# Routing rebuilt: normalized rows modulated by ScalarE, transposed back, and counted by products, with gate products of 128 columns

**Trace summary.** How to read it: one execution, slowest core, us unless ns; L and a number is a source line. 1 busy time by engine, 2 the same in 40 slices (tenths; PEclk the granted TensorE clock), 3 DMA queues, 4 the chain that set the end, 5 groups by cost and what they waited for, 6 DMA issues and landing times. The chain is left out here.

```text
span 650.2 us, 15247 instructions
## 1 busy us (share of the span) xinstructions
PE 566.0 (87%) x4093; PEld 360.7 (55%) x4094; DVE 493.9 (76%) x1532; ACT 392.2 (60%) x734; POOL 310.8 (48%) x531
## 2 busy tenths in 40 slices
PE   5676899999999999999998887799999999999910
PEld 3443444444434444434435644588888888888810
DVE  8997888888888888888836778787666666666627
ACT  3681677767677776657685476455555555555524
POOL 3000644656666564535462000566777777666410
PEclk9995999999999999999999898999999999999965
DMA  7283476524443333323121900111111111111159
GB/s 211 97 258 133 134 254 205 151 81 135 132 133 112 116 120 91 101 84 116 59 70 53 276 1 1 34 50 45 46 45 44 44 44 48 44 45 47 33 152 249
DMA packets 69945, 66.56 MB, mean 102 GB/s; under 512 B 9464, under 2 KB 59144, under 8 KB 69880
## 3 DMA queue, kind: packets, MB, share of 16 engines
q1 hardware_dynamic: 64608, 55.93, 28.1%
q0 software_dynamic: 4576, 9.38, 5.0%
q10 hardware_dynamic: 712, 0.66, 0.3%
HBM read 35.58 MB, written 30.21 MB: 101 GB/s over the span
## 5 line engine op out<-in xcount | busy, mean ns | idle before, releaser
L550 DVE CUSTOM_DVE_ANT_0 b_unused<-b_max_ps,above 128x512 bf16<-128x512 f32 (+2 forms) x384 | 182.1, 510 | 29.3 <-PE b_max_ps L608 20.6
L725 ACT ACTIVATE b_probs<-b_ab_ps 128x1024 f32<-128x1024 f32 x128 | 130.4, 1020 | 64.8 <-PE b_ab_ps L632 64.5
L772 POOL TENSOR_SCALAR_AFFINE_SELECT b_probs<-b_probs 128x256 f32<-128x256 f32 (+1 forms) x320 | 106.7, 361 | 110.4 <-ACT b_probs L725 102.5
L608 PE MATMUL b_max_ps<-k_own,q_pack 128*128 128x512 bf16 (+3 forms) x512 | 126.5, 311 | 17.8 <-DVE b_row_max L550 11.8
L608 PEld LDWEIGHTS b_max_ps<-k_own,q_pack 128*128 128x128 bf16 x512 | 43.1, 98 | 106.8 <-DVE b_row_max L550 83.5
L662 PE MATMUL b_o_ps<-b_probs,v_aug 128*32 128x512 f32 (+3 forms) x1024 | 94.8, 444 | 1.3 <-POOL b_probs L772 0.8
L1335 POOL DMA_INDIRECT y_rows<-d_y,dst x71 | 70.2, 988 | 46.1 <-DVE d_y L1511 39.2
L1497 DVE TENSOR_TENSOR d_g<-d_silu,d_ps 128x512 f32<-128x512 f32 x71 | 48.8, 687 | 42.4 <-ACT d_silu L1442 28.3
L1329 POOL DMA_INDIRECT h_ring<-h_rows,src x70 | 69.0, 986 | 23.0 <-issue 18.0
L632 PE MATMUL b_ab_ps<-q_pack,k_own 128*128 128x512 bf16 (+2 forms) x384 | 76.4, 308 | 0.1
L1448 ACT ACTIVATE d_g_hi<-d_ps 128x512 fp32r<-128x512 f32 x71 | 42.4, 598 | 39.4 <-PE d_ps L1380 39.4
(11 more groups left out here) (222 smaller groups left out, 1008.3 us busy)
## 6 DMA issues: line engine op xcount, KB each, us to landing
sums<-out_T SPq DMA_DIRECT2D x32, 256.0 KB, 2.1
q_pack<-q_rows SPq DMA_DIRECT2D x64, 98.0 KB
k_rows<-pieces SPq DMA_DIRECT2D x24, 256.0 KB, 3.1
q_rows<-pieces SPq DMA_DIRECT2D x24, 256.0 KB, 3.2
k_own<-k_rows SPq DMA_DIRECT2D x64, 96.0 KB
b_raw<-in_w_T SPq DMA_DIRECT2D x16, 256.0 KB, 3.7
x<-in_x SPq DMA_DIRECT2D x4, 512.0 KB, 4.7
scratch<-sums SPq DMA_DIRECT2D x8, 256.0 KB, 3.4
```

The source lines that it names most:

```text
L550: last = nc.vector.tensor_tensor_reduce(unused[:, at, c:c + n], max_ps[at][:, c:c + n], above[:, L - n:L], 1.0, -LOWEST, ALU.add, ALU.max, ...
L608: last = nc.tensor.matmul(bank[:, c:c + 128 * (i + 1)], q_pack[:, gv, j // 2, i * 128:(i + 1) * 128], k_own[:, gv, j, 0:128 * (i + 1)], st ...
L725: nc.scalar.activation(probs[:, g % 2, j // 2, 1024 * (j % 2):1024 * (j % 2 + 1)], ab_ps[:, 1024 * (j % 2):1024 * (j % 2 + 1)], ACT.Exp, s ...
L772: nc.gpsimd.affine_select(out=p, in_=p, pattern=pattern, compare_op=ALU.is_ge, fill=0.0, base=0, channel_multiplier=-1).then_inc(masked, 1)
```

**Timings so far.**

| what | value |
| --- | --- |
| time, median of three runs | 651.51 us (651.28 to 653.06) |
| profiled execution: time, span | 652.01 us, 650.2 us |
| TensorE busy | 566.0 us (87%) |
| VectorE busy | 493.9 us (76%) |
| ScalarE busy | 392.2 us (60%) |
| GpSimd busy | 310.8 us (48%) |
| first VectorE instruction of routing | 347.25 us |
| first TensorE instruction of the expert phase | 408.93 us |

**Task.**

```python
# x (8, 512, 128); mod = silu(c) @ wmod gives six vectors of 128 per batch
h = layernorm(x) * (1 + ca) + sa
x = x + ga * attention(h)                 # 16 heads of 8, causal
h = layernorm(x) * (1 + cb) + sb
logits = h @ gate_w.T                     # 4096 tokens, 8 experts
weights, selected = phi_routing(logits)   # two experts per token
out = zeros
for e in range(8):
    g = silu(h @ w1[e].T) * (h @ w3[e].T)          # 512 wide
    out = out + wte[:, e:e+1] * (g @ w2[e].T)
x = x + gb * out
```

**Patch.** The sums of the last batch are read from DRAM with each denominator already eight times, VectorE divides, and the trip of the reciprocals through DRAM is left out. The normalized rows are transposed unmodulated, and ScalarE multiplies and adds while it copies them out of PSUM. Rows for the later gathers are made by transposing the modulated columns back. The gate product takes 128 columns, the 8 of the gate and 120 of the constants behind them, and 8 are copied out. Selection runs in two halves of 16 tiles. Counts over tiles come from matrix products with a 0/1 matrix in place of five scan additions, and the filler products of TensorE are distributed anew.

```diff
+        slot_ps, proj_ps, back_ps, trans_ps, gate_ps, inv_ps = ps[0], ps[1], ps[2:4], ps[4:6], ps[6:8], ps[1]
+        total_ps = trans_ps[0]
...
+        gate_wide = consts[:, CONSTS["gate_T"][0]:CONSTS["gate_T"][0] + 128]
...
                 sp.wait_ge(keep["sums_out"][par], 16 * (NB * G // 2))
-            sp.dma_start(den[:], heads[:, DK, :].rearrange("h (e n) -> h e n", e=DK)).then_inc(den_in, 16)
+            sp.dma_start(den, heads[:, DK:2 * DK, :]).then_inc(pv_in, 16)
             sp.dma_start(pv, heads[:, 0:DK, :]).then_inc(pv_in, 16)
-            sp.wait_ge(den_done, 1)
-            sp.dma_start(recips[H * LAST:H * NB, :].rearrange("h (e n) -> h e n", e=DK), den[:]).then_inc(recip_out, 16)
-            sp.wait_ge(recip_out, 16)
-            sp.dma_start(recip, recips[H * LAST:H * NB, None, :].broadcast_to([H, DK, L])).then_inc(pv_in, 16)
...
         def _(act):
-            def copy_hT(b):
+            def modulate(b):
                 act.wait_ge(trans_done, b + 1)
-                if b >= 2:
-                    act.wait_ge(gate_done, b - 1)
-                nc.scalar.activation(hT[:, b % 2, :], bank_of(b)[:], ACT.Copy).then_inc(hT_done, 1)
+                nc.scalar.activation(hT[:, b, :], trans_ps[b % 2][:], ACT.Identity,
+                                     bias=mod[:, SB_, b:b + 1], scale=mod[:, CB, b:b + 1]).then_inc(hT_done, 1)

             def copy_logits(b):
                 act.wait_ge(gate_done, b + 1)
-                nc.scalar.activation(logits[:, TB * b:TB * (b + 1), :].rearrange("p t e -> p (t e)"),
-                                     gate_ps[b % 2][:, 0:TB * E], ACT.Copy).then_inc(logits_done, 1)
+                nc.scalar.activation(logits[:, TB * b:TB * (b + 1), :], gate_ps[b % 2][:].rearrange("p (t c) -> p t c", c=128)[:, :, 0:E],
+                                     ACT.Copy).then_inc(logits_done, 1)
...
-                if b >= 2:
-                    act.wait_ge(scaled, b - 1)
                 for t in range(TB):
                     at = TB * b + t
-                    last = nc.scalar.activation(norm[:, b % 2, t, :], x1[:, at, :], ACT.Identity,
+                    last = nc.scalar.activation(h[:, at, :], x1[:, at, :], ACT.Identity,
                                                 bias=shift[:, at:at + 1], scale=root[:, at:at + 1])
-                last.then_inc(norm_done, 1)
             square_root(0, slice(0, TB * LAST))
             normalize(0)
+            normalize(2)
             for b in range(NB):
-                if b % 2 == 0 and b + 2 < NB:
-                    normalize(b + 2)
-                copy_hT(b)
+                modulate(b)
+                if b in (1, 3):
+                    normalize(b + 3)
                 if b:
                     copy_logits(b - 1)
                 if b == 4:
                     square_root(1, LAST_TILES)
+                if b == 6:
+                    nc.scalar.activation(number_wide, number[:, :, None].broadcast_to([128, 128, 16]), ACT.Copy).then_inc(wide_done, 1)
             copy_logits(NB - 1)
-            nc.scalar.activation(number_wide, number[:, :, None].broadcast_to([128, 128, 16]), ACT.Copy).then_inc(wide_done, 1)
+            for b in range(NB):
+                act.wait_ge(back_done, b + 1)
+                nc.scalar.activation(h_all[:, L * b:L * (b + 1)], back_ps[b % 2][:], ACT.Copy).then_inc(h_done, 1)
             nc.scalar.activation(place_wide, number[:, 1:2 * NT + 1, None].broadcast_to([128, 2 * NT, NSP]), ACT.Copy).then_inc(wide_done, 1)
-            act.wait_ge(raw_in, 16 * len(w2))
-            for w in w2:
-                nc.scalar.activation(w[:, :, 0:D], w[:, :, D:2 * D].bitcast(F32), ACT.Copy).then_inc(hi_done, 1)
-            act.wait_ge(gate_parts_done, 1)
-            for i in range(2):
-                nc.scalar.activation(parts[:, 4 * i:4 * i + 4, :].rearrange("p b c -> p (b c)"), across_ps[2 + i][:], ACT.Copy)
-
...
+            act.wait_ge(raw_in, 16 * len(w2))
+            for w in w2:
+                nc.scalar.activation(w[:, :, 0:D], w[:, :, D:2 * D].bitcast(F32), ACT.Copy).then_inc(hi_done, 1)
+            act.wait_ge(gate_parts_done, 1)
+            for i in range(2):
+                nc.scalar.activation(parts[:, 4 * i:4 * i + 4, :].rearrange("p b c -> p (b c)"), back_ps[i][:], ACT.Copy)
...
-            for a in (*scan, *base, ones):
-                last = nc.gpsimd.memset(a[:], 1.0 if a is ones else 0.0)
+            nc.gpsimd.memset(ones[:], 1.0).then_inc(zeroed, 1)
+            for a in (*base, full, chosen):
+                nc.gpsimd.memset(a[:], 0 if a is full else 0.0)
+            pool.wait_ge(same_done, 1)
+            for m in range(2):
+                last = nc.gpsimd.affine_select(out=earlier[:, m, 0:NT * E], in_=earlier[:, m, 0:NT * E], pattern=[[1, NT * E]],
+                                               compare_op=ALU.is_ge, fill=0.0, base=-128 * m - 1, channel_multiplier=-1)
             last.then_inc(zeroed, 1)
-
-            pool.wait_ge(pv_in, 32)
-            nc.gpsimd.tensor_tensor(pv, pv, recip, ALU.mult).then_inc(attn_done, 1)
...
-            def across(banks, part):
-
-                for b in range(NB):
-                    last = nc.tensor.matmul(banks[b // 4][:, b % 4 * D:(b % 4 + 1) * D],
-                                            mod[:, part, b:b + 1].broadcast_to([128, 128]), ident[:], start=True, stop=True)
-                return last
-
-            across(across_ps[0:2], CB).then_inc(across_done, 1)
-            across(across_ps[2:4], SB_).then_inc(across_done, 1)
-
             def project_last():
-                pe.wait_ge(attn_done, 1)
-                pe.wait_ge(hT_done, 3)
                 for t in range(TB):
+                    pe.wait_ge(attn_done, t + 1)
                     last = nc.tensor.matmul(proj_ps[:, t * D:(t + 1) * D], pv[:, t * 128:(t + 1) * 128], wout_ga[:, LAST, :],
                                             start=True, stop=True)
                 last.then_inc(proj_done, 1)

-            def transpose_batch(b, par, first):
-                if b == 5:
-                    pe.wait_ge(x1_done, 1)
-                elif b >= 2:
-                    pe.wait_ge(hT_done, b if b == 4 else b - 1)
-                if b == 0:
-                    pe.wait_ge(zeroed, 1)
-                keep_warm(bank_of(b), 8 if b == 0 else 2)
-                pe.wait_ge(h_done, b + 1)
+            def transpose_batch(b):
+                if b >= 2:
+                    pe.wait_ge(hT_done, b - 1)
+                if b % 2:
+                    pe.wait_ge(norm_odd, b // 2 + 1)
+                else:
+                    pe.wait_ge(norm_even, b // 2 + 1)
                 for t in range(TB):
-                    last = nc.tensor.transpose(bank_of(b)[:, t * 128:(t + 1) * 128],
-                                               h[:, TB * b + t, :], ident[:])
+                    last = nc.tensor.transpose(trans_ps[b % 2][:, t * 128:(t + 1) * 128], h[:, TB * b + t, :], ident[:])
                 last.then_inc(trans_done, 1)

-            def gate(b, par, first):
+            def gate(b):
                 pe.wait_ge(hT_done, b + 1)
-                if not first:
+                if b >= 2:
                     pe.wait_ge(logits_done, b - 1)
                 for t in range(TB):
-                    last = nc.tensor.matmul(gate_ps[par][:, t * E:(t + 1) * E], hT[:, par, t * 128:(t + 1) * 128], gate_w,
+                    last = nc.tensor.matmul(gate_ps[b % 2][:, t * 128:(t + 1) * 128], hT[:, b, t * 128:(t + 1) * 128], gate_wide,
                                             start=True, stop=True)
                 last.then_inc(gate_done, 1)

-            for b in range(0, NB, 2):
-                if b == 4:
+            def transpose_back(b):
+                if b >= 2:
+                    pe.wait_ge(h_done, b - 1)
+                for t in range(TB):
+                    last = nc.tensor.transpose(back_ps[b % 2][:, t * 128:(t + 1) * 128], hT[:, b, t * 128:(t + 1) * 128], ident[:])
+                last.then_inc(back_done, 1)
+
+            pe.wait_ge(zeroed, 1)
+            keep_warm(slot_ps, 20)
+            transpose_batch(0)
+            for b in range(NB):
+                if b == 3:
                     project_last()
-                for stage in (transpose_batch, gate):
-                    for par in range(2):
-                        stage(b + par, par, b == 0)
+                if b + 1 < NB:
+                    transpose_batch(b + 1)
+                gate(b)
+                if b in (1, 5):
+                    transpose_back(b // 4)
+            for b in range(2, 6):
+                transpose_back(b)
+
+            columns = NT * E + E
+            pe.wait_ge(chosen_done, 1)
+            for m in range(2):
+                last = nc.tensor.matmul(total_ps[:, 128 * m:128 * (m + 1)], chosen[:, 128 * m:128 * (m + 1)], ones[:], start=True, stop=True)
+            last.then_inc(totals_done, 1)
```

(187 more changed lines are left out.)

2 lines of the change are left out of this document (1 added, 1 removed).

**Forecast.** One VectorE chain through routing was taken to bound the kernel. From 651.5 us, 9 us gained at the first one-hot and half a microsecond for extra handovers gave 643 us, range 638.5 to 648.5.

**Effect.** Change in run time: -1.7%.

The changed kernel takes 640.84 us (639.55 to 642.33), the kernel before 652.28 us in the same comparison: a ratio of 0.9831, 95% interval 0.9801 to 0.9861, or 11.4 us by the medians.

A forecast was written before the change was run, and what follows sets the result against it.

The forecast's parts named there:

- Sixteen modulation passes: Batch normalization before routing's choice: passes of 0.69 us each leave VectorE for ScalarE's existing copy, taking off 11 us.
- the choice: Picking two experts per token: selection in halves, 7.5 us against 5.5, overlapping the last logits; complete 9 us earlier.
- four marks: Forecast times on the chain: last normalization 365, last logits about 368, choice complete 372.5, first one-hot about 381.
- gain of 9 us: At the first one-hot, where routing's VectorE chain was forecast to arrive 9 us earlier.
- the counts: Counting and places after the choice: some 8 us before, about 6 left with matrix products replacing scan additions.
- the wait for the places: Ahead of the first one-hot: ScalarE copies batches back, then widens the places in 4.03 us; 2.5 us given back.
- ScalarE's modulation: In the normalized batches' copy out of PSUM: ScalarE modulates in a copy it made anyway, with no cost given.
- about 5 us of dividing on VectorE: Last batch's denominators: four reciprocals of 0.94 us and four products on VectorE, about 5 us.
- the detour: The denominators' reciprocals going through DRAM, for which GpSimd waited 12.1 us; replaced by a division on VectorE.
- the way to lose everything: TensorE at the lower clock through gates, transposes back and one-hot products, each on the chain: about 655 us.
- slower: Whole kernel ends slower if TensorE, its fillers moved and cut, runs at the lower clock: about 655 us, chance 0.04.
- nothing lost behind the first one-hot: After the first one-hot: weight copies move to ScalarE's slack, nothing lengthens the chain, and the expert phase is untouched.

**Why the prediction was right, and what it had not seen.**

The prediction was 643 us, from 638.5 to 648.5; the changed kernel takes 640.84 us against 652.28, 0.9831 (0.9801 to 0.9861) of the time.

**The main cause.** Sixteen modulation passes of 0.69 us, 11 us, lay on VectorE in the kernel before, whose last logits came 28.64 us after routing's first VectorE instruction; the change gives them to ScalarE. The prediction named this, and it was so: with sixteen passes of that size put back on VectorE, and all else changed, the kernel took 649.69 us, and the first one-hot matrix came 9.4 us later, 8.0 of them at the end of the choice of experts. (Normalization did not move: before and after, ScalarE normalizes every second batch and VectorE the others. The description ahead and the prediction put all eight on VectorE; no term of the sum hangs on it.) Moving the passes would not have done it alone: TensorE had to keep its higher clock, and in the changed kernel it does so only with the wide gate products. With gate products of 8 columns in the otherwise changed kernel, the granted clock stood at 0.50 from 356 to 376 us, and the kernel took 648.69 us. Undoing one takes back 8.9 us of the 11.4 by the medians, undoing the other 7.9; they are conditions of one gain, and their sizes don't add. The wide products alone, in the kernel before, made 650.51 us of 651.36, within the uncertainty: VectorE still normalized the last batch as late, the first one-hot came only 1.89 us earlier, and 1.5 us of that were lost again at the start of the expert phase, in fillers at the lower clock.

**Where the 11 us lie.** In the profiled executions the changed kernel is 10.97 us ahead at the first one-hot: 7.82 up to the last logits, 1.53 in the choice (its first half runs while the last logits are made), 3.04 in counts and places, less 1.42 for the wait for ScalarE's widened copy of the places. The prediction's four marks were 17.75, 20.75, 25.25 and 33.75 us after routing's first VectorE instruction for the last normalization, the last logits, the choice and the first one-hot; the trace has 17.02, 20.82, 24.77 and 31.74. So its gain of 9 us there is 2 us short: 0.5 in the choice, 0.6 in the counts (6 us forecast, 5.42 measured), and the largest share, 0.95, in the wait for the places (2.5 us forecast between places and first one-hot, 1.55 measured, 1.44 of it idle). Selection and counts are read from the traces alone: no run put them back, and none made the two main changes without them.

**Passes and copies at their price.** The passes that left VectorE took 0.69 us each. The Trainium skill ("VectorE: DVE Perf Modes", on the TRN2 errata) gives (N+151)/0.96 ns for an f32 addition of two tensors, 691 ns at 512 elements; the trace agrees, and the multiplications took the same 0.69 us. ScalarE's modulation was forecast as free, inside the copy it made anyway; the modulated copy takes 0.76 to 0.78 us where the plain one, as in this row of the kernel before, took 0.57 to 0.60.

```profile
373.66 0.60 ACT L928 ACTIVATE c_hT<-c_ps 128x512 f32<-128x512 f32 x1 [1.02 <-PE c_ps L1040]
```

The Trainium skill ("ScalarE: Activation LUTs", under what a table load costs) puts each scale or bias read per partition at about 93 ns, by which 0.19 us is the estimate for two; the trace agrees.

**The denominators.** The prediction traded the trip of the reciprocals through DRAM for about 5 us of dividing on VectorE, which was nearly right (3.76 us of reciprocals and some 0.9 us of products). But the 12.1 us that GpSimd waited for the trip, which it gave as the detour's size, were no measure of its worth. With the trip put back into the changed kernel the time was 643.57 us, 2.7 us more than the whole change by medians whose intervals overlap, and 1.4 us at the first one-hot. With the trip left out of the kernel before, the division given to VectorE and nothing else changed, the time rose to 657.64 us from 651.15: VectorE, the chain, had more to do, TensorE ran short of work meanwhile (2.36 us busy of 6), and its granted clock read 0.61 and then 0.50.

**What the prediction had not seen.** It named the lower clock as the way to lose everything, at 655 us, and gave "slower" a chance of 0.04, but it blamed the filler products. It gave the 128-column gate products no term at all, so that the clock held was not worked out; here it was lucky. A batch's gate products took 1.06 us wide and 1.72 us narrow, because the narrow ones ran at 0.50. The loss, when the narrow products brought it about, was smaller than forecast: 648.69 us, still 0.9946 (0.9923 to 0.9968) of the kernel before, since the choice and the counts keep their share.

**Given back later.** The forecast saw nothing lost behind the first one-hot. In the profiled execution 2.4 us are: with 12 filler products instead of 36 TensorE stood idle for 3.84 us ahead of the first one-hot products, which ran at a granted clock of 0.50, and the expert phase began at 0.58. With 36 put back, which reach up to those products, both read 1.00, the inverted list was copied 1.54 us earlier, the expert phase's first VectorE instruction came 2.92 us earlier, and the time was 639.93 us. The first of these is the fillers' doing; for the clock at the start of the expert phase this is not shown, since other kernels had it high with 12 fillers and low with 36. In the two profiled executions, 9.7 us apart, too small a gain before the one-hots and a loss behind them that was put at nothing cancel in part. That is luck; by the medians the gain was 11.4 us, against 8.5 forecast.

**What to carry to other kernels.**

A change that moves work off the busiest engine can hand the pace to the next one. Where that is TensorE, as here, its granted clock in that very stretch can decide whether the gain arrives: look at the clock by stretch, in the kernel before and in the one planned. Place filler products so that they reach up to the work they are for: 36 that ended 4.90 us ahead of it did not hold the clock here, 36 that reached it did. A long wait of an engine off the chain (12.1 us here) says little of what its removal is worth (1.4 us at the first one-hot); what it displaces on the chain does. Parts of a rebuild that look independent should be undone one at a time, because two of them can each take back most of the same gain.

**What the runs showed of the hardware that was not expected.**

Sixteen times the columns cost next to nothing: at the full clock, the gate products of two batches took 1.91 us with 8 columns in the kernel before and 2.01 us with 128 columns in that same kernel.

```profile
359.45 1.91 PE L1049 MATMUL c_ps<-scratch,c_hT 128*128 128x8 f32 x16
```

```profile
358.71 2.01 PE L1051 MATMUL c_ps<-scratch,c_hT 128*128 128x128 f32 x16
```

TensorE's records can fill a stretch at the lower clock. In the kernel with narrow gate products, transposes and products followed one another without a gap from 356 to 368 us (6.00 us busy of 6.00, twice), and the granted clock was 0.50, the lower of its levels of 1.2 and 2.4 GHz; with wide ones in the same order it was 1.00 at 5.89 us of 6.00. What exactly the clock follows was not tried; in the kernel before, narrow products held 1.00 at 356 to 362. The ten timed executions of the changed kernel with narrow products took 647.27 to 649.32 us at a mean granted clock of 0.940 to 0.945, but for one at 643.80 us and 0.950.

A reciprocal on VectorE is dear: 0.94 us for 128x128 f32 and 0.54 us for 128x64 (with the trip put back), so about 6 ns per column by their difference, where the f32 passes of 512 columns took 0.69 us in all.
